# Twelve scatter planes, a one-step norm in the attention loop, and half of an early zeroing

### Which function is being tuned?

```
x = x + layernorm(attn(layernorm(x)))      # 16 sequences of 256; batch norm on qkv, causal softmax, two projections
h = layernorm(x)
scores = softmax(h @ gate_w.T).T           # 16 experts
topk_weight, topk_idx = top_k(scores, 512) # each expert takes its 512 best tokens
xg = h[topk_idx]
hid = gelu(xg @ Wg.T) * (xg @ Wu.T)        # 512 wide
eo = (hid @ Wd.T) * topk_weight
out = zeros.at[topk_idx].add(eo) + gelu(h @ Sg.T) * (h @ Su.T) @ Sd.T
x = x + layernorm(out)
```

### Which lines change?

1. The 16 experts go to twelve planes and not eight: experts 0 to 3, 6, 9, 10 and 15 have one each, and (4, 5), (7, 8), (11, 12), (13, 14) share. The planes of four experts more are zeroed, loaded and added; four of the twelve are zeroed by the DMA queue behind the first loads, during the first layer norm, the other eight where all eight stood. VectorE adds a plane after expert `closing + 4` and `closing + 5`, before `closing + 6` and `closing + 7`.
2. In the attention loop the two inverse roots of a step (of the output norm and of the second norm) are no longer one GpSimd operation over four columns, with the second norm's shifted by two steps, but two over two columns each; the second norm's statistics follow in the same step. The squared softmax sums go from GpSimd (two operations) to VectorE (one). The last three sequences are normalized on VectorE in one pass each. GpSimd's last five constants are set after the loop.
3. The softmax over the first three quarters of the tokens starts two steps sooner, the search's digit tables are made inside the loop's last steps, and scores are transposed, copied and narrowed in two parts (three quarters, one quarter).

Its core:

```
-    SHARES = ((0, 1), (2, 3), (4, 5), (6, 7), (8, 9), (10, 11), (12, 14), (13, 15))
+    SHARES = ((0,), (1,), (2,), (3,), (4, 5), (6,), (7, 8), (9,), (10,), (11, 12), (13, 14), (15,))
...
         PLACES = 4
+        EARLY_ZEROS = 4
...
         SOFT = ((0, 3 * NT // 4), (3 * NT // 4, NT))
-        SOFT_STEP = B + 3
+        SOFT_STEP = B + 1
+        ON_VECTOR = B - 3
...
+            sp.wait_ge(zeros_set, 1)
+            for m in range(EARLY_ZEROS):
+                for b in range(2):
+                    zero(m, 2 * b, 2 * b + 2)
+
...
-            sp.wait_ge(zeros_set, 1)
-            for m in range(NPL):
+            for m in range(EARLY_ZEROS, NPL):
                 for b in range(2):
                     zero(m, 2 * b, 2 * b + 2)
...
                 sp.wait_ge(scattered[n % OB], 16 * NS * (n // OB + 1))
-                need(sp, plane_added, 4 * (m - 1))
                 for seg in range(4):
+                    if m >= 2:
+                        sp.wait_ge(plane_added, 4 * (m - 2) + seg + 1)
                     t = slice(8 * seg, 8 * seg + 8)
                     sp.dma_start(arrived[k][:, t, :], planes_v[m][:, t, :]).then_inc(plane_loaded[k][seg], 16)
...
             sp.wait_ge(scattered[(E - 1) % OB], 16 * NS * (E // OB))
-            sp.wait_ge(plane_added, 4 * (NPL - 2))
             for i, (lo, hi) in enumerate(LAST_LOADS):
+                sp.wait_ge(plane_added, 4 * (NPL - 3) + (hi + 7) // 8)
                 sp.dma_start(arrived[(NPL - 1) % 2][:, lo:hi, :], planes_v[NPL - 1][:, lo:hi, :]).then_inc(sum_loaded[i], 16)
...
+            pool.sem_inc(consts_ready, 1)
...
+            def body(h, k):
+                s4 = stage(h, k, 4, B)
+                if s4 and not (isinstance(s4[0], int) and s4[0] >= ON_VECTOR):
+                    n, hh, kk = s4
+                    pool.wait_ge(norm_var, n + 1)
+                    need(pool, xr_turned, n - 1)
+                    need(pool, xr_stored[kk], 16 * hh)
+                    nc.gpsimd.tensor_tensor(xr[:, kk, :, :], x_sb[:, ds(2 * n, 2), :],
+                                            mv2[:, kk, :, 0:1].to_broadcast([P, 2, D]),
+                                            ALU.subtract).then_inc(xr_less_mean, 1)
+                    pool.wait_ge(xr_less_mean, n + 1)
+                    pool.wait_ge(norm_pow, n + 1)
+                    nc.gpsimd.tensor_tensor(xr[:, kk, :, :], xr[:, kk, :, :],
+                                            norm_rstd[:, kk, :].unsqueeze(2).to_broadcast([P, 2, D]),
+                                            ALU.mult).then_inc(xr_ready, 1)
+                if s := stage(h, k, 3, B):
+                    n, _, kk = s
+                    pool.wait_ge(norm_var, n + 1)
+
+                    need(pool, xr_ready, n - 1)
+                    nc.gpsimd.tensor_tensor(norm_rstd[:, kk, :], norm_veps[:, kk, :], neg_half[:, 0:2],
+                                            ALU.pow).then_inc(norm_pow, 1)
+                if s := stage(h, k, 2, B):
+                    n, _, kk = s
+                    pool.wait_ge(f_squared, 2 * n + 2)
+                    pool.wait_ge(psums_squared, n + 1)
+                    nc.gpsimd.tensor_tensor(f_veps[:, kk, :], square_sum[:, kk, :], eps_psum2[:, kk, :],
+                                            ALU.add).then_inc(f_var, 1)
+                    pool.wait_ge(f_var, n + 1)
+
+                    need(pool, x2_ready, 2 * n - 2)
+                    nc.gpsimd.tensor_tensor(f_rstd[:, kk, :], f_veps[:, kk, :], neg_half[:, 0:2],
+                                            ALU.pow).then_inc(f_pow, 1)
+
+            pipeline(pool, body, A_STEPS, A_LO, A_HI)
+
             step(nc.gpsimd.iota(slot_row[:], pattern=[[1, CAP]], base=0, channel_multiplier=0,
...
-            def body(h, k):
-                if s := stage(h, k, 1, B):
-                    n, _, kk = s
-                    pool.wait_ge(exp_done, 2 * n + 2)
-                    need(pool, f_var, n - 1)
-                    pool.sem_inc(pool_waited, 1)
-                    for j in range(2):
-                        nc.gpsimd.tensor_scalar(eps_psum2[:, kk, j:j + 1], psums[:, kk, j:j + 1], psums[:, kk, j:j + 1], EPS,
-                                                ALU.mult, ALU.mult).then_inc(psums_squared, 1)
-                if s := stage(h, k, 4, B):
-                    n, hh, kk = s
-                    pool.wait_ge(norm_var, n + 2)
-                    need(pool, xr_turned, n - 1)
-                    need(pool, xr_stored[kk], 16 * hh)
-                    nc.gpsimd.tensor_tensor(xr[:, kk, :, :], x_sb[:, ds(2 * n, 2), :],
-                                            mv2[:, 1 - kk, :, 0:1].to_broadcast([P, 2, D]),
-                                            ALU.subtract).then_inc(xr_less_mean, 1)
-                    pool.wait_ge(xr_less_mean, n + 1)
-                    pool.wait_ge(norm_pow, n + 2)
-                    nc.gpsimd.tensor_tensor(xr[:, kk, :, :], xr[:, kk, :, :],
-                                            rstd2[:, 1 - kk, 2:4].unsqueeze(2).to_broadcast([P, 2, D]),
-                                            ALU.mult).then_inc(xr_ready, 1)
-                if s := stage(h, k, 2, B + 2):
-                    n, _, kk = s
-
-                    if not isinstance(n, int) or n < B:
-                        pool.wait_ge(f_squared, 2 * n + 2)
-                        pool.wait_ge(psums_squared, 2 * n + 2)
-                        need(pool, norm_pow, n - 1)
-                        pool.sem_inc(pool_waited, 1)
-                        nc.gpsimd.tensor_tensor(veps2[:, kk, 0:2], square_sum[:, kk, :], eps_psum2[:, kk, :],
-                                                ALU.add).then_inc(f_var, 1)
-                        pool.wait_ge(f_var, n + 1)
-                    pool.wait_ge(norm_var, n + 1)
-
-                    need(pool, xr_ready, n - 2)
-                    nc.gpsimd.tensor_tensor(rstd2[:, kk, :], veps2[:, kk, :], neg_half[:, 0:4],
-                                            ALU.pow).then_inc(norm_pow, 1)
-
-            pipeline(pool, body, A_STEPS, A_LO, A_HI)
...
-            for p in range(2):
-                pe.wait_ge(soft_dve[p], 5)
-            for a in range(4):
+            pe.wait_ge(soft_dve[0], 5)
+            for a in range(3):
                 last = nc.tensor.transpose(bank[0][:, a * P:(a + 1) * P],
                                            score[:, 8 * a:8 * a + 8, :].rearrange("p t e -> p (t e)"), ident[:, :])
             last.then_inc(score_turned, 1)
+            pe.wait_ge(soft_dve[1], 5)
+            nc.tensor.transpose(bank[7][:, 0:P], score[:, 24:32, :].rearrange("p t e -> p (t e)"),
+                                ident[:, :]).then_inc(score_turned, 1)
...
+                    need(dve, f_var, n - 1)
+                    dve.wait_ge(exp_done, 2 * n + 2)
+                    nc.vector.scalar_tensor_tensor(out=eps_psum2[:, kk, :], in0=psums[:, kk, :], scalar=EPS,
+                                                   in1=psums[:, kk, :], op0=ALU.mult, op1=ALU.mult).then_inc(psums_squared, 1)
+                s4 = stage(h, k, 4, B)
+                if s4 and isinstance(s4[0], int) and s4[0] >= ON_VECTOR:
+                    n, hh, kk = s4
+                    dve.wait_ge(norm_pow, n + 1)
+                    need(dve, xr_turned, n - 1)
+                    need(dve, xr_stored[kk], 16 * hh)
+                    for j in range(2):
+                        last = nc.vector.tensor_scalar(xr[:, kk, j, :], x_sb[:, 2 * n + j, :], mv2[:, kk, j, 0:1],
+                                                       norm_rstd[:, kk, j:j + 1], ALU.subtract, ALU.mult)
+                    last.then_inc(xr_ready, 1)
+                if isinstance(h, int) and 2 * h + k == SOFT_STEP + 2:
+                    soft_scale(0)
+                    search_digits()
                 if s := stage(h, k, 3, B):
 
                     n, _, kk = s
-                    dve.wait_ge(norm_pow, n + 1)
+                    dve.wait_ge(f_pow, n + 1)
                     for j in range(2):
                         xt = x_sb[:, ds(2 * n + j, 1), :].rearrange("p a d -> p (a d)")
                         nc.vector.scalar_tensor_tensor(out=xt, in0=bank[5 + kk][:, j * D:(j + 1) * D],
-                                                       scalar=rstd2[:, kk, j:j + 1],
+                                                       scalar=f_rstd[:, kk, j:j + 1],
                                                        in1=xt, op0=ALU.mult, op1=ALU.add).then_inc(x2_ready, 1)
                     for j in range(2):
                         dve.wait_ge(x2_ready, 2 * n + 1 + j)
                         dve.sem_inc(dve_waited, 1)
-                        nc.vector.bn_stats(stat2[:, 1 - kk, j, :],
+                        nc.vector.bn_stats(stat2[:, kk, j, :],
                                            x_sb[:, ds(2 * n + j, 1), :].rearrange("p a d -> p (a d)")).then_inc(x2_stats, 1)
-                if s := stage(h, k, 2, B + 2):
-
```

(130 more changed lines are left out.)

### What does the profiler show before the change?

How to read it: one execution, slowest core, us unless ns; L and a number is a source line. 1 busy time by engine, 2 the same in 40 slices (tenths; PEclk the granted TensorE clock), 3 DMA queues, 4 the chain that set the end, 5 groups by cost and what they waited for, 6 DMA issues and landing times.

```text
span 392.2 us, 6441 instructions
## 1 busy us (share of the span) xinstructions
PE 316.9 (81%) x1843; PEld 222.1 (57%) x1843; DVE 254.8 (65%) x755; ACT 167.5 (43%) x416; POOL 264.8 (68%) x321
## 2 busy tenths in 40 slices
PE   3988899997478997889999999699769969832930
PEld 1976688886434555656666776466346526531410
DVE  5753376665698778747676667478447737683493
ACT  2652576675247985154444444134313414200074
POOL 4326688788523553477787788887878878887085
PEclk9996999998589999699999999889899969985995
DMA  8600123332249999335445596829565584727716
GB/s 242 221 28 14 41 69 108 101 114 82 94 48 389 401 406 406 144 107 185 141 118 138 189 273 200 263 48 345 117 201 187 137 279 62 245 45 222 240 32 182
DMA packets 47278, 67.30 MB, mean 172 GB/s; under 512 B 12624, under 2 KB 33104, under 8 KB 47248
## 3 DMA queue, kind: packets, MB, share of 16 engines
q1 hardware_dynamic: 39200, 57.16, 42.7%
q0 software_dynamic: 7680, 8.92, 11.3%
q10 hardware_dynamic: 368, 0.86, 0.7%
HBM read 37.30 MB, written 25.43 MB: 160 GB/s over the span
## 4 chain that ended last, share of the span: by engine, by line
PE 41%; POOL 27%; issue 12%; DVE 9%; DMA 6%; ACT 3%; POOLq 1%; ACTq 0%; DVEq 0%
POOL ffn_plane L652 12%; POOL xg L632 7%; PE bank L978 6%; PE bank L869 4%; PE bank L954 3%; PE bank L955 3%; PE bank L956 3%; PE bank L894 2%; PE bank L897 2%; PE bank L1024 2%; DMA ffn_plane<-eo,place 2%; PE bank L737 2%; DVE hits L1425 2%; POOL rstd L608 2%; DMA xg<-token_table,idx 1%
## 5 line engine op out<-in xcount | busy, mean ns | idle before, releaser
L652 POOL DMA_INDIRECT ffn_plane<-eo,place x64 | 91.1, 1424 | 19.8 <-issue 18.9
L632 POOL DMA_INDIRECT xg<-token_table,idx x64 | 70.0, 1094 | 23.7 <-issue 17.4
L1183 ACT ACTIVATE gelu<-bank 128x512 f32<-128x512 f32 x64 | 38.2, 597 | 85.8 <-PE bank L956 82.0
L978 PEld LDWEIGHTS bank<-w_down,hid 128*128 128x128 f32 x512 | 59.2, 192 | 5.9 <-issue 4.5
L978 PE MATMUL bank<-w_down,hid 128*128 128x128 f32 x512 | 60.2, 276 | 1.8 <-issue 1.7
L1568 DVE TENSOR_TENSOR hid<-gelu,bank 128x512 f32<-128x512 f32 x64 | 43.9, 686 | 20.9 <-PE bank L956 20.7
L954 PE MATMUL bank<-xgT_hi,w_gu_hi 128*128 128x512 f16 x128 | 51.6, 403 | 1.6 <-DVE xgT_lo L1542 1.6
L955 PE MATMUL bank<-xgT_lo,w_gu_hi 128*128 128x512 f16 x128 | 51.7, 404 | 0.0
L956 PE MATMUL bank<-xgT_hi,w_gu_lo 128*128 128x512 f16 x128 | 51.1, 399 | 0.0
L1542 DVE TENSOR_TENSOR xgT_lo<-bank,xgT_hi 128x512 f16<-128x512 f32 x16 | 11.1, 691 | 24.8 <-ACT xgT_hi L1178 24.8
L1208 ACT ACTIVATE xn<-bank,fin_less,fin_rstd 128x128 f32<-128x128 f32 x32 | 11.7, 464 | 34.8 <-POOL fin_less L677 34.8
(11 more groups left out here) (250 smaller groups left out, 712.0 us busy)
## 6 DMA issues: line engine op xcount, KB each, us to landing
ffn_plane<-hid SPq DMA_DIRECT2D x16, 1024.0 KB, 16.2
w_gu<-in_w_experts SPq DMA_DIRECT2D x16, 512.0 KB, 6.9
xT<-ffn_plane SPq DMA_DIRECT2D x16, 512.0 KB, 6.3
early<-ffn_plane SPq DMA_DIRECT2D x14, 512.0 KB, 6.3
w_down<-in_w_experts SPq DMA_DIRECT2D x16, 256.0 KB, 3.1
x_sb<-in_x SPq DMA_DIRECT2D x8, 256.0 KB, 4.8
xT_now<-xT SPq DMA_DIRECT2D x16, 128.0 KB, 2.0
token_table<-xr SPq DMA_DIRECT2D x16, 128.0 KB, 1.9
```

What stands on the lines that cost most here:

```text
L632: nc.gpsimd.indirect_dma_start(out=xg[:, k, t, :], out_offset=None, in_=table[:, :], in_offset=bass.IndirectOffsetOnAxis(ap=idx[:, n, t:t ...
L652: nc.gpsimd.indirect_dma_start(out=planes[plane_of(n)][:, :], out_offset=bass.IndirectOffsetOnAxis(ap=place[:, n, t:t + 1], axis=0), in_=e ...
L978: last = nc.tensor.matmul(made, hid[:, k, c, t * P:(t + 1) * P], w_down[:, k, c * P:(c + 1) * P], start=c == 0, stop=c == IC - 1)
L1183: nc.scalar.activation(gelu[:, c % 2, :], bank[2 + c % 2][:, :], ACT.Gelu, scale=1.0 / W_UP).then_inc(gelu_done, 1)
```

### What were the times without the change?

| | |
|---|---|
| median of 3 runs | 392.97 us (392.36 to 393.55) |
| the profiled execution's own time | 393.98 us |
| its span, first to last instruction | 392.2 us |
| busy in the span: PE, DVE, ACT, POOL | 316.9, 254.8, 167.5, 264.8 us |
| mean granted TensorE clock | 0.903 |
| DMA in the span | 67.30 MB, mean 172 GB/s |
| chain that ended last, by engine | PE 41%, POOL 27%, issue 12%, DVE 9%, DMA 6%, ACT 3% |

### What was predicted before the run?

Bounds: GpSimd's inverse roots alternating with VectorE at the attention loop's end, then GpSimd's indirect DMAs from first gather to last scatter. 392.97 - 10.5 - 2.3 gives about 380 us, range 371 to 389.

### Faster or slower?

Change in run time: +1.5%.

The changed kernel takes 399.04 us (median of 4 runs, 397.31 to 400.46) against 393.04 us for the kernel before: 1.0152 times, 95% interval 1.0108 to 1.0195. It is slower by 6.0 us, where 380 us were forecast. The profiled execution took 400.46 us, its span is 398.7 us against 392.2 us.

The account below looks back on a forecast made before the run.

Parts of the forecast that it names:

- 10.5 us forecast: Attention loop and its end, ahead of the search: start, steps, second norm and scores in two parts together save 10.5 us.
- 2.3 us forecast: Expert stage: cheaper scatters 9.3 us, less 6 us for two landings and 1 us VectorE interference; net about 2 us.
- both waits: Expert stage, 12 behind 11 and 14 behind 13: each waits for a landing, some 3 us showing, 6 us in all.
- the early zeroing: Early half of the zeroing: falls where the DMA queues were idle, so it costs nothing.
- The 2 us for the start: Attention loop start: GpSimd joins at 43.72 us after its constants; five constants less should give 2 us.
- The 3 us over the steps: Attention loop steps: squares sums moved from GpSimd's path to VectorE should give some 3 us.
- The end: Attention loop end, 88.43 to 107.86 us: unshifted second norm saves 4 us, scores turned in two parts 1.5 us.
- the 9.3 us forecast: Expert stage: 16 scatters become bypass (0.97 us) instead of adding (1.55 us), 0.58 us each, 9.3 us.
- The adds on VectorE: Expert stage: sixteen more adds of 1.22 us, 19.5 us more VectorE; GpSimd leads by several experts, so 1 us interference.
- the rival: Expert stage: sixteen adds stall VectorE and TensorE until GpSimd runs dry, 19.5 us on path, 400 us; slower overall 0.06.

### Why was the prediction wrong?

The forecast was 12.8 us less, and the profiled span grew by 6.5 us. Of these 19 us some 11 are missing ahead of the search (10.5 us forecast, 0.9 us lost), 2 between the search and the first gather, 5 from there to expert 14's landing (2.3 us forecast, 2.4 us lost) and 1 behind it. The front is the larger part of the miss; the waits at the tail are why the kernel is slower than before at all.

**The main cause: two exposed landings, taken for 6 us, measured as 12 us.** In the changed kernel expert 12's scatter stands right behind expert 11's in the same plane, and 14's behind 13's, with no gather between, so GpSimd waits until the last row has landed. The forecast named both waits and gave each 3 us, from a landing of 3.74 us behind an adding scatter. They took 6.09 and 5.87 us. With the pairs interleaved as (11, 13) and (12, 14) both vanish and the kernel takes 390.45 us, 0.9883 times the kernel before where the change takes 1.0152: 10.6 us, and 9.7 us where the same interleaving was tried on top of another edit, both on one chip. The mis-sized part is traffic. Each wait falls together with the load of a finished plane, 2 MB; with those two loads cut to an eighth (the sums then lack the rest) the waits were 3.00 and 2.07 us, near the forecast, and the ratio 0.9983. The landing used for the estimate had come from a place with no such load beside it (35 GB/s, against 342 and 305 GB/s in the two waits).

**The front: 10.5 us forecast, nothing measured.** The step that failed first is that the early zeroing "falls where the DMA queues were idle: nothing". The queue was idle, but the attention loop's first tokens stand in it behind 8 MB of zeros: the first slice landed after 11.8 us, where 2.1 us was the most before, TensorE waited 2.6 us for it, and the loop's first inverse root came at 48.44 us (46.73 and 47.72 us in two more runs with the same front), no sooner than the 46.71 us before, although five of GpSimd's constants no longer stood ahead of it. With only these token slices moved to ScalarE's DMA queue that root came at 43.51 us, the search began at 106.07 us (107.18 us in a second run with that queue) and not at 111.02 us (109.31 us at the soonest with the slices behind the zeros), and the ratio fell from 1.0152 to 1.0079. So the zeros cost 2 to 5 us of the front; the rest of the forecast the new loop does not give even without them.

The Trainium skill, "DMA: Bandwidth & Descriptors", section "Queues, rings and completion order", says that each DMA engine takes one queue's descriptors in order and turns between queues packet by packet. The trace agrees: 11.8 us in line behind the zeros, 8.0 us beside them from another queue.

**The loop itself brings a third of its forecast.** With the new loop put into the kernel before, without extra planes or early zeros, the time was 391.63 us, 0.9915 times before: 3.3 us. The 2 us for the start were about right (2.9 us). The 3 us over the steps were not there: a step takes 3.55 us and took 3.56 us. The chain of the kernel before, from its view of 0 to 130 us, gave no ground for them: between these two rows it runs through TensorE and ScalarE, without one row of GpSimd.

```profile
50.42 0.68 PE bank L810 x4
...
79.55 0.67 ACT probs L1095 x3
```

The end was misread: the squares at 88.43 us that the sum started from belong to the thirteenth of sixteen sequences; the last one's are added up at 97.89 us. From there to the search the new loop takes 9.62 us for 12.19 us, but its last three rounds take 10.64 us for 8.76 us. By the order of the timeline the second norm, no longer two steps behind, now stands between one sequence's squares and the next; that reason was read, not isolated.

**The adding scatters: right in kind and size, one expert too many.** Scatters were busy 91.1 us before and 80.9 us after, 10.2 us for the 9.3 us forecast; in the other profiled runs it was 88.5 us with eight planes and 80.2 to 87.2 us with twelve, so the size is rough. But the path leaves the scatters with expert 14, whose landing releases the last plane to be added on VectorE; expert 15's scatter was and is behind it. Of experts 0 to 14 seven added before and four do now, so three count and not four, about 7 us at the forecast's 0.58 us a scatter.

**The adds on VectorE: right, and the rival's time for the wrong reason.** The strongest way to the other side was a stall by sixteen more adds, at 400 us, and the kernel took 399.04 us. Yet from its second gather on GpSimd idled over its usual 0.30 us nowhere but in the two waits, and the runs that lose the excess keep every add, so the nearness of the two numbers is chance. With both faults taken away (pairs interleaved, first tokens on the other queue) and all forty-four adds in place the kernel takes 386.0 us, 6.5 us less than the 392.48 us that the kernel before took beside it; 13 us had been forecast.

**What stays open.** Between the search's first count and the first gather the changed kernel took 53.8 us against 51.7 us; the other profiled runs with the new loop took 51.3 to 53.9 us. One profile each does not tell a cause from scatter there. With two planes zeroed early in place of four the search began at 106.02 us and the first scatter came 5.3 us sooner, and still the kernel took 401.76 us, 1.021 times before: its scatters were busy 87.2 us and not 80.9 us, for a reason that no run shows.

### What carries over to other kernels?

An ordered pair of writes costs what has to land between them at that place: look at what else the DMA engines do just then, and put other work between the two before splitting more pairs. An idle DMA engine is not a free queue: ask which small transfer will stand in line behind a large one, and give it a queue of its own. Follow the chain to the piece that is really released last, and count a saving only up to there.

### What did the runs show of the hardware?

How long the last of four scatters takes to land depends on what else moves: expert 13's took 6.02 us from its issue with a plane load of 2 MB beside it, and 2.23 us in the same place with that load cut to an eighth. A small transfer that waited behind zeros on SyncE's queue for 11.8 us still took 8.0 us from ScalarE's queue while the zeros ran, against 2.1 us at most at that place in the kernel before, so here the second queue shortened the wait and did not remove it.
